# First three pairs of batches written out in their own order, in a two-layer mixture kernel on one core

## The edit

The sequences of pairs 0, 1 and 2 are written out on SyncE, TensorE, ScalarE and VectorE; from pair 3 on (LATER) the loop is as it was. The helpers are cut into smaller steps so that they can be placed one by one. The small steps of the start stand in another order: layer 0 of batch 1 comes ahead of the first product, T3 is made after the scale of W is known (ScalarE waits for it from piece 16 on), and in pair 0 routing and the halves of pair 1 (layer 0 of batches 2 and 3, gates of batch 2, A21 and the sums) come behind the pieces of W. The bound and the scale of the second half of W are placed in pairs 1 and 2 in another way. Layer 0's first two matrices are loaded from ScalarE's queue, and only the one row of ids that they need is awaited; Wr is loaded from GpSimd's queue; x of batches 2 to 9 is loaded by halves.

```diff
         def _(sp):
             def load_matrix(b):
-                if b > 1:
-                    sp.wait_ge(wc_made, b - 1)
...
+            def load_half(b, h):
+                if b > 1:
+                    sp.wait_ge(raw_filled, 4 * (b - 2) + 2 * h + 2)
+                sp.dma_start(x_half(b, h).rearrange("p u n -> p (u n)"), x[b, :, h * (D // 2):(h + 1) * (D // 2)]
+                             ).then_inc(x_loaded[b % 2], 16)
...
-            sp.dma_start(ids[:, 1, :], lang.rearrange("(a b) -> a b", a=1).to_broadcast([P, B])).then_inc(ids_in, 16)
+            sp.dma_start(ids[0:1, 0, :], cond.rearrange("(a b) -> a b", a=1)).then_inc(ids_in, 16)
             load_x(0)
             load_x(1)
             load_chunk(0)
-            sp.wait_ge(ids_in, 32)
-            load_matrix(0)
-            load_matrix(1)
             load_chunk(1)
             sp.dma_start(a_words.rearrange("p (k n) -> p k n", n=ER), aT.rearrange("(k p) n -> p k n", p=P)
                          ).then_inc(a_in, 16)
-            sp.dma_start(wr_words.rearrange("p (k n) -> p k n", n=E), wrT.rearrange("(k p) n -> p k n", p=P)
-                         ).then_inc(wr_in, 16)
+            sp.dma_start(ids[:, 1, :], lang.rearrange("(a b) -> a b", a=1).to_broadcast([P, B])).then_inc(lang_in, 16)
             load_chunk(2)
             load_chunk(3)
             sp.dma_start(b_words, bT).then_inc(b_in, 16)
             for i in range(4, 8):
                 load_chunk(i)
-            load_x(2)
+            sp.wait_ge(ids_in, 16)
+            load_half(2, 0)
+            spill(0, A12)
+            spill(0, A11)
+            load_half(2, 1)
             load_matrix(2)
-            spill(0, A11)
-            spill(0, A12)
-            load_x(3)
+            load_half(3, 0)
+            load_half(3, 1)
             load_matrix(3)
-            for j in (S3, A22, S1):
-                spill(0, j)
-
-            for p in range(NP - 1):
+            store11(0, 0)
+            spill(0, S4)
+            load_half(4, 0)
+            spill(0, S1)
+            load_half(4, 1)
+            load_matrix(4)
+            spill(0, S2)
+            store12(0, 0)
+            spill(0, S3)
+            spill_gated(0)
+            store21(0, 0)
+            store22(0, 0)
+            spill(1, A11)
+            spill(0, A22)
...
+
+            for p in range(LATER, NP - 1):
                 spill(p, S4)
                 spill(p, S2)
...
         def _(pool):
+            pool.dma_start(wr_words.rearrange("p (k n) -> p k n", n=E), wrT.rearrange("(k p) n -> p k n", p=P)
+                           ).then_inc(wr_in, 16)
...
+            load_next(0)
+            for n in range(NEXT_PIECES):
+                store_piece(n)
 
...
-            def turn_gated(b):
+            def turn_gated(b, x_before, w_before=4):
                 pe.wait_ge(gated_in, b + 1)
                 if b > 0:
                     pe.wait_ge(gated_low_in, b)
-                pe.wait_ge(x_pow_in, min(B, b + 3))
-                if b >= 2 * NEXT_SHARE + 2:
-                    pe.wait_ge(w_pow_in, 4)
+                pe.wait_ge(x_pow_in, x_before)
+                pe.wait_ge(w_pow_in, w_before)
...
             turn_x(1, 0, 0)
+            layer0(0, (0,))
             spread_x(1)
-            layer0(0)
-            turn_w(0, 2)
+            layer0(0, range(1, 3))
+            turn_w(0, 2, 0)
+            layer0(0, (3,))
             spread_w(0)
-            turn_w(1, 2)
+            layer0(1, (0,))
+            turn_w(1, 2, 0)
+            layer0(1, (1,))
             spread_w(1)
             route(0)
-            turn_w(2, 2)
+            layer0(1, (2,))
+            turn_w(2, 2, 0)
+            layer0(1, (3,))
             spread_w(2)
-
-            for p in range(NP - 1):
+            product(0, 0, M1)
+            turn_gated(0, 2, 3)
+            product(0, 0, M2)
+            route(1)
+            product(0, 0, M6, {6: lambda: turn_gated(1, 2, 3)})
+            product(0, 0, M5, {3: lambda: turn_x(2, 2, 3), 5: lambda: spread_x(2)})
+            product(0, 0, M7)
+            turn_x(3, 2, 3)
+            product(0, 0, M4, {1: lambda: spread_x(3)})
+            layer0(2)
...
+            for p in range(LATER, NP - 1):
                 product(0, p, M1)
-                if p == 0:
-                    turn_x(2, 0, 3)
-                    layer0(1)
-                    spread_x(2)
-                turn_gated(2 * p)
...
+            def bound(n, i):
                 j, half = CHUNKS[i]
                 act.wait_ge(w_in[i], 16)
-                if i == 0:
-                    act.wait_ge(x_sums_in, 10)
+                act.wait_ge(x_sums_in, 10)
+                if n > 0:
+                    act.wait_ge(bound_in, n)
                 if i % 4 == 0:
...
-            def split_a1(p):
+            def split_a1(p, js=(A11, A12)):
                 act.wait_ge(evac_in, p + 1)
-                for j, into, gone in ((A11, f11, S2), (A12, f12, S4)):
+                for j in js:
+                    into, gone = (f11, S2) if j == A11 else (f12, S4)
...
                         act.wait_ge(b_low_in, 3)
-                        act.wait_ge(t_made, 4)
+                        act.wait_ge(t_made, 1)
+                    if n == 4:
+                        act.wait_ge(t_made, 3)
+                    if n == 16:
+                        act.wait_ge(t3_made, 1)
                     if n >= 2:
...
+            def next_bound(n):
+                act.wait_ge(next_in, 16 * (n + 1))
+                nc.scalar.activation(stage, stage, ACT.Abs, accum_out=w_sums[:, 8 + n:9 + n]).then_inc(next_bound_in, 1)
...
 
+            act.wait_ge(ids_in, 16)
+            for b in range(2):
+                which = act.value_load(ids[0:1, 0, b:b + 1], min_val=0, max_val=S - 1)
+                act.dma_start(wc_in[:, b, :], w0[bass.ds(which, 1), :, :].rearrange("a c t -> (a c) t")
+                              ).then_inc(matrix_loaded[b], 16)
             bound_x(0)
             bound_x(1)
             split_x(0)
+            bound(0, 1)
             split_x(1)
-            bound(0)
-            bound(1)
             split_a1(0)
-            act.wait_ge(w_scale_in, 1)
-            nc.scalar.activation(ra_parts[:, :, 0, 0:ER], a_words.rearrange("p (k n) -> p k n", n=ER), ACT.Copy,
-                                 scale=w_scale[:, A:A + 1]).then_inc(ra_high_in, 1)
-            nc.scalar.activation(ra_parts[:, :, 0, ER:RA], wr_words.rearrange("p (k n) -> p k n", n=E), ACT.Copy,
-                                 scale=w_scale[:, WR:WR + 1]).then_inc(ra_high_in, 1)
-            bound(2)
-            bound(3)
-            act.wait_ge(w_scale_in, 2)
-            act.wait_ge(b_diff_in, 1)
-            for c, at in enumerate((0, 2, 1)):
-                nc.scalar.activation(b_parts[:, c, 0, :], b_words[:, at * NQ:(at + 1) * NQ], ACT.Copy,
-                                     scale=w_scale[:, BT:BT + 1]).then_inc(b_high_in, 1)
-            for i in range(4, 8):
-                bound(i)
+            split_a()
+            bound(1, 0)
+            split_wr()
+            bound(2, 2)
+            bound(3, 3)
+            split_b()
+            bound(4, 4)
+            bound(5, 5)
+            bound(6, 6)
+            bound(7, 7)
+            split_a2(0)
             pieces(0, 4)
             exponentials(0)
+            pieces(4, 1)
+            split_s3(0)
+            pieces(5, 3)
+            split_a22(0)
+            pieces(8, 2)
+            split_gated(0)
+            split_s1(0)
+            pieces(10, 1)
             bound_x(2)
-            pieces(4, 2)
-            split_a2(0)
-            split_s3(0)
-            pieces(6, 2)
-            split_a22(0)
-            split_s1(0)
+            pieces(11, 1)
             snap1(0, 0)
-            split_gated(0)
+            split_s2(0)
+            pieces(12, 1)
+            exponentials(1)
+            split_s4(0)
+            split_gated(1)
+            snap2(0, 0)
+            pieces(13, 3)
             split_x(2)
-            pieces(8, 2)
+            pieces(16, 4)
             bound_x(3)
-            pieces(10, 2)
-            exponentials(1)
-            split_s2(0)
-            split_s4(0)
-            for p in range(NP - 1):
-                if p > 0:
-                    snap1(0, p)
-                    split_gated(2 * p)
-                    tick(p, 0)
-                    split_s4(p)
-                    split_s2(p)
-                    exponentials(2 * p + 1)
-                    tick(p, 1)
+            snap5(0, 0)
+            pieces(20, 4)
...
+            for p in range(LATER, NP - 1):
+                snap1(0, p)
+                split_gated(2 * p)
...
+            def low_a1(p, j):
+                dve.wait_ge(high_in[j], p + 1)
+                nc.vector.tensor_tensor(low(j), tiles(f11 if j == A11 else f12), high(j), ALU.subtract
+                                        ).then_inc(low_in[j], 1)
...
+            def make_s3(p):
+                dve.wait_ge(full_in, 6 * p + 6)
```

(274 more changed lines are left out.)

332 lines of the change are left out of this document (179 added, 153 removed).

## The program it belongs to

```python
def L0(x, condition, weights):                 # weights 16 x 128 x 128
    return einsum('bct,bcd->bdt', x, weights[condition])

def L1(x, language_ids, W, Wr, A, B):          # W 2048 x 2048
    base = einsum('btd,od->bto', x, W)
    logits = einsum('btd,ed->bte', x, Wr) + 5.0 * one_hot(language_ids, 8)[:, None, :]
    topw, topi = top_k(logits, 2)
    gates = sum(one_hot(topi, 8) * softmax(topw)[..., None], axis=-2)
    h = einsum('btd,erd->bter', x, A)
    return base + 2.0 * einsum('bter,bte,eor->bto', h, gates, B)

x = x + L0(x, itok_B_0_15, L0_weights)
x = x + L1(x, itok_B_0_7, W, Wr, A, B)
```

## The kernel as it stood

| | before |
|---|---|
| median of 3 runs | 1597.1 us (1593.6 to 1598.09) |
| profiled execution | 1594.12 us |
| its span | 1592.3 us |
| TensorE matmul busy | 1469.2 us (92%) |
| VectorE busy | 700.5 us (44%) |
| ScalarE busy | 568.0 us (36%) |
| mean granted TensorE clock | 0.977 |

### One profiled run, no edit

One profiled execution on the slowest core, in us unless ns is written; L12 is line 12 of the kernel. 1 busy time (PEld: TensorE's weight loads), 2 busy tenths in 40 slices (PEclk: granted clock), 3 DMA queues, 4 the chain that ended last, 5 costly groups with the idle time before them and its releaser, 6 DMA issues.

```text
span 1592.3 us, 22878 instructions
## 1 busy us (share of the span) xinstructions
PE 1469.2 (92%) x8968; PEld 758.6 (48%) x8968; DVE 700.5 (44%) x1585; ACT 568.0 (36%) x1029; POOL 105.6 (7%) x160
## 2 busy tenths in 40 slices
PE   1257799899999999999999999999999999999999
PEld 1133455455655565555555644444444444444444
DVE  4986665776787677776877640000000000000000
ACT  5566565555564656464656420000000000000000
POOL 0000000011211111111111000000000000000000
PEclk9768999999999999999999999999999999999999
DMA  8113465444654555454545176434333444433441
GB/s 313 64 68 119 159 237 194 156 152 151 209 196 151 164 187 187 148 169 161 200 159 173 74 254 238 128 128 131 124 122 123 126 128 131 124 122 123 125 127 46
DMA packets 91707, 242.51 MB, mean 152 GB/s; under 512 B 12497, under 2 KB 20433, under 8 KB 91345
## 3 DMA queue, kind: packets, MB, share of 16 engines
q1 hardware_dynamic: 81488, 209.58, 38.8%
q0 software_dynamic: 10112, 31.47, 6.5%
HBM read 135.76 MB, written 105.25 MB: 151 GB/s over the span
## 4 chain that ended last, share of the span: by engine, by line
PE 50%; DVE 1%; DMA 1%; ACT 1%; issue 0%; SPq 0%; ACTq 0%; DVEq 0%
PE bank_x L563 15%; PE bank_z L563 13%; PE raw L563 10%; PE bank_y L563 6%; PE ps_ra L499 1%; PE bank_x L517 1%; PE raw L481 1%; PE bank_z L517 1%; PE bank_y L517 1%; DMA out<-out_sb 1%; PE raw L517 1%; ACT wall L847 0%; DVE x_ring L1017 0%; ACT x_ring L678 0%; DVE full L1091 0%
## 5 line engine op out<-in xcount | busy, mean ns | idle before, releaser
L563 PE MATMUL bank_x<-wall,comb 128*128 128x512 f16 x2304 | 521.7, 382 | 11.4 <-ACT out_sb L799 6.6
L563 PE MATMUL bank_z<-wall,comb 128*128 128x512 f16 x1536 | 346.9, 383 | 12.4 <-DVE wall L1162 12.4
L563 PEld LDWEIGHTS bank_x<-wall,comb 128*128 128x128 f16 x2304 | 224.2, 98 | 279.3 <-issue 21.4
L563 PEld LDWEIGHTS bank_z<-wall,comb 128*128 128x128 f16 x1536 | 151.3, 99 | 194.5 <-issue 19.4
L1148 DVE SCALAR_TENSOR_TENSOR out_sb<-bank_z,back,out_sb 128x512 f32<-128x512 f32 x32 | 24.0, 749 | 436.2 <-PE bank_z L517 436.2
L563 PE MATMUL bank_y<-wall,comb 128*128 128x512 f16 x768 | 177.2, 385 | 0.0
L563 PE MATMUL raw<-wall,comb 128*128 128x512 f16 x768 | 171.0, 379 | 2.5 <-ACT out_sb L794 2.5
L690 ACT ACTIVATE x_ring<-x_ring,x_scale 128x512 f16<-128x512 f32 x128 | 88.4, 714 | 104.1 <-DVE x_ring L1017 100.3
L563 PEld LDWEIGHTS raw<-wall,comb 128*128 128x128 f16 x768 | 75.1, 98 | 93.3 <-issue 2.9
L563 PEld LDWEIGHTS bank_y<-wall,comb 128*128 128x128 f16 x768 | 73.4, 99 | 86.8 <-issue 3.2
L499 PE MATMUL ps_ra<-ra_parts,comb 128*128 128x136 f16 x1536 | 100.3, 227 | 11.8 <-DVE comb L1083 6.4
(11 more groups left out here) (158 smaller groups left out, 1224.3 us busy)
## 6 DMA issues: line engine op xcount, KB each, us to landing
x_spill<-comb SPq DMA_DIRECT2D x105, 512.0 KB, 3.2
comb<-x_spill SPq DMA_DIRECT2D x105, 512.0 KB, 3.3
x_ring<-x SPq DMA_DIRECT2D x64, 512.0 KB, 5.7
out<-out_sb SPq DMA_DIRECT2D x111, 256.0 KB, 4.2
w_spill<-wall POOLq DMA_DIRECT2D x112, 128.0 KB, 2.3
wall<-w_spill SPq DMA_DIRECT2D x7, 2048.0 KB, 10.3
wall<-wT SPq DMA_DIRECT2D x8, 1024.0 KB, 11.1
wall<-wT POOLq DMA_DIRECT2D x8, 1024.0 KB, 6.0
```

Of the source, the lines that this page charges most:

```text
L563: mm = nc.tensor.matmul(into[:], left, tile[:, right * NQ:(right + 1) * NQ], start=(opens and k == 0 and part + right == 0), stop=(k == KH ...
```

## Measured

New time over old: 0.9912, so faster.

| | before | after |
|---|---|---|
| median | 1595.65 us | 1581.83 us (1577.42 to 1582.86, 4 runs) |
| ratio to before | | 0.9912, 95% interval 0.9898 to 0.9927 |
| profiled span | 1592.3 us | 1580.2 us |
| TensorE matmul busy | 1469.2 us | 1478.2 us |
| mean granted clock | 0.977 | 0.977 |

The account below looks back on a forecast made before the run. VectorE and what is coupled to it bound the changed stretch. M3 of pair 0 30 us earlier, less 8 given back, plus 2, less 1 for doubt: 1597 - 23 = 1574 us, between 1562 and 1591.

Parts of the forecast that it names:

- the finer order: Up to M3 of pair 0: VectorE idles 24 us in this stretch, of which finer steps should recover about 10.
- What bounds it: Where the change acts, VectorE and what is coupled to it bound the kernel: busy 32.97 of 35.3 us from 39.3 us.
- M3 of pair 0 near 140 us: Last product of pair 0 should start near 140 us instead of 170.35 us, 30 us earlier.
- 17 us of work put off: VectorE work of pair 1 and batch 4 goes behind pair 0's last W pieces, about 17 us.
- The start's 3 us: T3 (4.42 us) leaves the path to the W scale and wrT's issue no longer holds SyncE 6.87 us: 3 us more.
- Giving back 8 us: Between M1 and M6 of pair 1, the halves' 17 us of VectorE work exceeds the products beside them by 6 to 10 us.
- The 2 us for the placement of the second W scale: Later pairs gain perhaps 2 us from the scale turn moved into fewer waits.
- The strongest way to slower: Written-out ScalarE and VectorE orders wait on each other, pairs 1 and 2 stall, clock near half: 1604 us; slower 0.08.

## Looking back

### Why the prediction was right, and which of its terms were not

The forecast was 1574 us with a range of 1562 to 1591; measured were 1581.8 us, a gain of 13.8 where 23 were forecast. The direction and the main mechanism (VectorE's work for pair 1 put behind the W pieces of pair 0) held, and two fifths of the forecast size didn't come. Three of its terms were off: the start was worth 9 us and not 3, the finer order 2 to 5 us and not 10, and what pair 1 gives back was larger than 6 to 10 us. The first two errors nearly cancel at M3 of pair 0, and that is luck.

**The main cause.** Two parts add up. The start reaches the scale of W 11.9 us earlier (59.9 against 71.8 us), of which 4.4 us are T3 moved behind it: with queues and order of the start alone the kernel before took 1585.5 us, 8.9 us less, and kept a lead of 9 us through pairs 0 to 3. And VectorE's work for pair 1 stands behind the last W pieces of pair 0, so that TensorE has pair 0's products while it is done: with the old start and only this part, 1590.8 us, 5.1 us less. Ratios 0.9937 (0.9913 to 0.9961) and 0.9968 (0.9955 to 0.9981), product 0.9905, against 0.9912 (0.9898 to 0.9927) of the whole. The intervals of the start alone and of the whole overlap; that the late part brings something of its own rests on its own run.

**What bounds it: VectorE, with what is coupled to it.** Held. From 67 us to M3 of pair 0 all of TensorE's waits are for VectorE, 29.1 us, 19.6 of them for W pieces. With the first four pieces moved ahead of T3 the first product started 5.2 us earlier and the time was the same (ratio 0.991, 0.9883 to 0.9937). No run made VectorE itself faster.

**M3 of pair 0 near 140 us.** It started at 141.4 us, 28.9 us earlier. The sum behind it was 17 us of work put off, 10 us of idle time recovered and 3 us of start. The sum came out, its split did not. The start alone brought M3 from 170.4 to 161.3 us, 9 us instead of 3. The rest can be read from what VectorE does up to the start of M3, in the kernel before, with the start alone, and with the whole change (columns: stretch, its length, busy time of TensorE, its weight loads, VectorE, ScalarE and GpSimd with instructions, granted clock, DMA share, GB/s):

```profile
0.00:170.35 170.35, 72.78 (x513) 43.60 (x514) 124.39 (x234) 101.05 (x151) 1.01 (x8) 0.84 0.39 141
```

```profile
0.00:161.29 161.29, 75.88 (x513) 45.66 (x514) 124.06 (x234) 101.12 (x151) 2.30 (x9) 0.80 0.42 149
```

```profile
0.00:141.41 141.41, 68.72 (x414) 39.01 (x415) 106.60 (x197) 87.82 (x126) 2.30 (x9) 0.86 0.36 126
```

From the second to the third VectorE has 17.5 us less to do: the 17 us of put-off work held. Its idle time falls from 37.2 to 34.8 us only. So the finer order of the steps recovered 2.4 us, not 10 (5.0 us in another execution with the same order up to there, whose M3 started at 138.8 us); from the first to the second it fell by 8.7 us, by the start.

**The start's 3 us.** This step failed in size and in cause. It named Wr's issue, 6.87 us on SyncE's queue, and T3. Moving Wr to GpSimd's queue freed nothing there: the issue behind it, that of the language ids, now takes 9.79 us, and the next part of W is issued at 16.58 instead of 17.37 us. The lines of SyncE's queue after:

```profile
4.37 2.34 SPq L338 DMA_DIRECT2D wall<-aT  x1
6.75 9.79 SPq L340 DMA_DIRECT2D ids<-lang  x1
16.58 1.24 SPq L296 DMA_DIRECT2D wall<-wT  x2
```

What came in its place were two things that the forecast passed over. The first matrix of layer 0, asked for on ScalarE's queue, is used at 10.68 instead of 14.59 us, and everything moves by these 3.9 us (with the queues alone: 3.9 us at pair 3, 2.7 us in the time). And TensorE turns the tops of A and Wr ahead of a layer-0 group that waits for ScalarE; VectorE's 5.6 us wait for that turn is gone, with the queues alone it was still there. VectorE's first use of it stands at 28.46 instead of 37.49 us, the same 9 us. This order wasn't run by itself, nor were the other moves of the start (T3, the sums and bounds, layer 0 of batch 1): together they make the difference between the start's 8.9 us and the queues' 2.7 us.

**Giving back 8 us.** Mis-sized: by M1 of pair 3 the lead fell from 28.9 to 13.2 us. 5.0 us of it were no loss but TensorE's own work put off as well (routing of batch 2 and layer 0 of batch 3 now lie between the starts of M3 and of M1 of pair 1: 12.4 us instead of 7.4), which the sum left out when it took M3's start as a measure. The true giving back is in pair 1: 65.4 instead of 52.5 us from its M1 to pair 2's, 12.9 us. TensorE idles 7.6 us more, for VectorE's norms of batches 4 and 5 and the low half of A22, and is busy 5.3 us longer. The kernel with the old start and the same late part has the same work in pair 1 and a mean granted clock of 1.00 there:

```profile
164.86:225.97 61.11, 53.44 (x399) 29.80 (x396) 40.72 (x101) 39.22 (x65) 3.00 (x4) 1.00 0.64 226
```

It is busy 53.4 us where the changed kernel is busy 56.8 and the one before 51.5. So of the 5.3 us 3.3 are the low clock and 2.0 TensorE's own work put into this stretch. The added waits alone, 7.6 us, lie in the 6 to 10 us that were forecast; left out were the clock and TensorE's own work behind M3 (5.0 and 2.0 us). Nine matmuls of M5 behind a wait took 3.79 us, the next nine 2.12 us:

```profile
185.56 0.27 PE L638 MATMUL ps_g<-ident,x_top 128*1 128x128 f32 x1 [1.91 <-DVE x_top L1136]
...
185.91 3.79 PE L615 MATMUL bank_z<-wall,comb 128*128 128x512 f16 x9
...
189.73 2.12 PE L615 MATMUL bank_z<-wall,comb 128*128 128x512 f16 x9
```

The granted clock of the two groups, and of the nine matmuls of M2 behind the longest wait (2.78 us):

```profile
185.91:189.70 3.79, 3.79 (x11) 1.27 (x10) 1.84 (x4) 2.25 (x3) 0.75 (x1) 0.55 0.01 2
189.73:191.80 2.07, 2.07 (x13) 1.01 (x12) 1.75 (x11) 0.00 (x0) 0.00 (x0) 1.00 0.85 235
```

```profile
172.05:175.80 3.75, 3.75 (x11) 1.42 (x11) 0.43 (x3) 1.23 (x1) 0.00 (x0) 0.54 0.48 198
```

So the slow groups ran nearly all at the low one of the two levels, 1.2 GHz, at 421 ns each, and the other at 2.4 GHz, at 236 ns each with the end of the group in it; 24 at full clock took 5.34 us, which makes 215 ns for each of the 15 more. The Trainium skill (TensorE: Matmul & The Clock Gate, Part 1, "Wait — 56ns, not 53.3ns?") has a matmul of 512 columns start every 426.7 ns at 1.2 GHz and every 215.7 ns at 2.4 GHz; the trace agrees with the second, and is near the first, in groups that did not run wholly at that level. The forecast counted the waits of pair 1 and not the clock that can go with them. Not every wait brings it: the 2.66 us wait at 160.7 us in the same pair was followed by a granted clock of 1.00.

Is the put-off work then worth anything, or only put off? It is worth something, but the part that is kept varies. Two kernels that differ in the place of the last four pieces, behind pair 1's halves or ahead of them, took 1590.9 and 1584.4 us (ratios 0.9977, 0.9966 to 0.9987, and 0.9923, 0.9906 to 0.9939); their M1 of pair 1 lies 12.4 us apart, their M1 of pair 3 8.6 us. With the old start and the whole late part the lead was 12.9 us at M1 of pair 1 and 7.5 us at M1 of pair 3, and 5.1 us in the time. The whole change led the start alone by 14.9 and 4.4 us at these two marks. So between three and seven tenths of the lead at M1 of pair 1 are kept, and the rest comes back as waits on TensorE and low clock. VectorE's free time doesn't set this part: in the kernel before it was idle 21.0 us in pair 1, more than twice the 9.3 us of work that came into it, and yet TensorE waited 7.6 us more. The engines work in a fixed order, and some of that work wasn't done when the product behind it was due.

**Pairs 1 and 2 otherwise.** The 2 us for the placement of the second W scale held: pair 2 takes 58.1 instead of 60.4 us, and the wait of 4.1 us for that scale is gone. Whether ScalarE's own waits for the loads of the second half of W cost pair 1 anything stays open. They are behind TensorE's 2.8 us wait for batch 4's norm. With these bounds taken later that wait fell to 0.7 us, but a bound now stood right ahead of batch 5's norm, for which TensorE then waited 3.8 us, and the kernel took 1584.4 us, ratio 0.9923 (0.9906 to 0.9939), no gain on 0.9912.

**The strongest way to slower**, orders that stall each other in pairs 1 and 2 with the clock near half, came in small: pair 1 took 12.9 us longer, against a lead of 23.9 us at its M1, at a mean granted clock of 0.95; pair 2 took 2.2 us less.

**What stays open.** The late part wasn't divided further into routing, halves and the tighter interleaving of pieces. A mark (the start of a product) comes from one execution each: from pair 3 on the profiled executions of all variants differ by up to 6 us (1300 to 1306 us), and up to M3 of pair 0, where the changed kernel and the one with only ScalarE's bounds later are the same, they stand 2.6 us apart (141.4 and 138.8 us). So a difference of marks below 4 us says little, unless it stands at all marks alike, as the 3.9 us of the queues do. The kernel with the last pieces put back and the bounds not moved had M1 of pair 3 at 292.2 us, 7.2 us behind the one with them moved, and nearly the same time (ratios 0.9978 and 0.9977). The first mark is that of an execution of 1599.67 us, the slowest of twelve with a median of 1592.78 us, and the other that of one of 1590.62 us, near its median of 1590.88 us: the slow execution shows in the mark, and it isn't shown that the order is slower.

### What to carry to other kernels

Before a pipeline is full, ask of each piece of the bounding engine's work which product needs it, and put what the next stage needs behind what this stage waits for. Expect to keep only a part of what the first mark gains (three to seven tenths here), even where the bounding engine has free time enough in the next stage: ask of each piece that was put off whether it is done before the product that needs it. Compare two kernels at marks with the same work behind them, and look whether the profiled execution is near the median of its runs. A new wait of TensorE can cost more than its length, as the clock behind it may be low: two of the three longest waits in pair 1 were followed by nine slow matmuls, which took 1.7 us longer than nine at full clock. A short instruction that another engine waits for should not stand in an in-order queue behind one that waits itself: here a wait of 5.6 us of VectorE went away with such a place. What it is worth by itself wasn't measured, and the queue that looked busy went on only 0.8 us earlier.

### What the runs showed of the hardware beyond what was expected

- A long DMA issue on a queue need not belong to that transfer. With the 6.87 us issue (Wr) taken off SyncE's queue, the one that came next to that place took 9.79 us; the queue went on at 16.58 instead of 17.37 us. From 10 to 20 us the DMA engines moved 354 GB/s before and 345 GB/s after, at a busy share above 1.0 in both.
- Waits of TensorE of about the same length did and didn't bring the low clock. In pair 1 of the changed kernel the granted clock was 0.54 behind a wait of 2.78 us and 0.55 behind one of 1.91 us, but 1.00 behind one of 2.66 us. With the old start and the same late part TensorE waited 7.7 us in pair 1, 2.7 us at the longest, and the mean granted clock was 1.00.
